# Head stacks from 32-row quadrants on the tensor engine, and one quarter of the maxima subtracted by the GpSimd engine

**Trace summary.** One profiled execution on the slowest core, in us unless ns is written; L12 is line 12 of the kernel. 1 busy time (PEld: TensorE's weight loads), 2 busy tenths in 40 slices (PEclk: granted clock), 3 DMA queues, 4 the chain that ended last, 5 costly groups with the idle time before them and its releaser, 6 DMA issues.

```text
span 147.5 us, 6505 instructions; the slowest of 8 cores (145.0 to 147.5 us)
## 1 busy us (share of the span) xinstructions
PE 127.8 (87%) x2967; PEld 109.9 (74%) x2967; DVE 120.8 (82%) x202; ACT 94.5 (64%) x127; POOL 21.9 (15%) x39
## 2 busy tenths in 40 slices
PE   0099977855999999997999999999999998997873
PEld 0079742543888989985998998999998886996563
DVE  5594769989867999999729999999999999942831
ACT  3039562892697799988916949949798557840040
POOL 8452174500000000000000000120000061000220
PEclk9999999999999999999779999999999999999999
DMA  5794098893640360045000000000000000000001
GB/s 106 158 249 125 2 263 212 238 279 81 119 99 4 76 136 12 4 99 114 9 4 4 4 4 0 4 7 4 4 18 4 4 4 4 10 17 0 4 0 36
DMA packets 17146, 9.32 MB, mean 63 GB/s; under 512 B 10840, under 2 KB 16608, under 8 KB 16992
## 3 DMA queue, kind: packets, MB, share of 16 engines
q1 hardware_dynamic: 17120, 8.92, 24.9%
HBM read 6.29 MB, written 2.64 MB: 61 GB/s over the span
## 4 chain that ended last, share of the span: by engine, by line
PE 67%; DVE 19%; issue 6%; ACT 3%; DMA 2%; POOL 1%; DVEq 0%; ACTq 0%; POOLq 0%
PE ps_s L424 12%; PE ps_s L417 9%; PE ps_x L466 6%; PE ps_x L487 6%; PE ps_x L446 5%; PE ps_x L438 4%; DVE k L956 4%; PE ps_s L552 3%; DVE q L956 3%; PE ps_s L429 3%; PE ps_x L561 2%; PE ps_s L466 2%; DMA weights<-x 2%; PE ps_x L539 2%; ACT weights L737 2%
## 5 line engine op out<-in xcount | busy, mean ns | idle before, releaser
L1012 DVE TENSOR_TENSOR weights<-weights,mb 128x2048 f32<-128x2048 f32 (+1 forms) x17 | 36.9, 2172 | 0.0
L737 ACT COPY weights<-ps_s 128x1024 f32<-128x1024 f32 x32 | 31.8, 1020 | 5.9 <-PE ps_s L424 5.1
L745 ACT ACTIVATE weights<-weights 128x2048 f32<-128x2048 f32 (+1 forms) x17 | 30.7, 1815 | 2.5 <-DVE weights L1012 2.3
L424 PE MATMUL ps_s<-qq,tr 128*128 128x32 bf16 x640 | 26.4, 194 | 1.0 <-issue 1.0
L417 PE MATMUL ps_s<-qh,k 128*128 128x64 bf16 x512 | 25.5, 193 | 0.4 <-ACT weights L737 0.4
L417 PEld LDWEIGHTS ps_s<-qh,k 128*128 128x128 bf16 x512 | 20.8, 98 | 3.6 <-ACT weights L737 1.2
L424 PEld LDWEIGHTS ps_s<-qq,tr 128*128 128x128 bf16 x640 | 22.4, 100 | 1.1 <-issue 1.1
L987 DVE TENSOR_TENSOR mtmp<-weights 128x1024 f32<-128x1024 f32 x15 | 18.3, 1218 | 2.2 <-ACT weights L737 2.1
L1266 POOL TENSOR_TENSOR rstd<-var,minus_half 128x1 f32<-128x1 f32 x4 | 2.2, 557 | 101.4 <-DVE var L1036 101.4
L751 ACT COPY mb<-ps_x 128x512 f32<-128x512 f32 x16 | 9.4, 590 | 11.0 <-PE ps_x L446 10.9
L1002 DVE TENSOR_REDUCE top<-ps_x 128x4 f32<-128x512 f32 x16 | 10.9, 682 | 4.0 <-PE ps_x L438 3.7
(11 more groups left out here) (135 smaller groups left out, 195.3 us busy)
## 6 DMA issues: line engine op xcount, KB each, us to landing
stack_q<-weights SPq DMA_DIRECT2D x6, 288.0 KB, 3.8
tv<-relv_ext SPq DMA_DIRECT2D x1, 1536.0 KB, 8.7
qq<-stack_q SPq DMA_DIRECT2D x6, 256.0 KB, 5.1
qh<-stack_q SPq DMA_DIRECT2D x6, 128.0 KB, 4.4
stack_q<-weights SPq DMA_DIRECT2D x3, 192.0 KB, 4.7
w_sb<-w SPq DMA_DIRECT2D x2, 256.0 KB, 4.5
weights<-stk SPq DMA_DIRECT2D x1, 512.0 KB, 7.0
cst_sb<-cst SPq DMA_DIRECT2D x1, 352.0 KB, 3.5
```

The lines of the kernel that those rows point to most:

```text
L424: mm = pe.matmul(cols[:, :, q:q + 2], tr[:, j0:j0 + P], qq[:, g % 2, :, UQ * j + q:UQ * j + q + 2], start=False, stop=(q == UQ - 2), skip_ ...
L737: act.copy(dst, src).then_inc(evacuated, 1)
L745: act.activation(v, v, ACT.Exp, scale=SCALE).then_inc(exped, 1)
L1012: dve.tensor_tensor(v, v, m, ALU.subtract).then_inc(shifted, 1)
```

**Starting point.**

- time, median of 3 runs (range): 149.32 us (147.62 to 149.81)
- profiled execution: its time, its span on the slowest core: 149.33 us, 147.5 us
- spans of the eight cores: 145.0 to 147.5 us
- busy, tensor engine matmuls / weight loads: 127.8 us (87%) / 109.9 us (74%)
- busy, vector engine: 120.8 us (82%)
- busy, scalar engine: 94.5 us (64%)
- busy, GpSimd engine: 21.9 us (15%)

**Computes.**

```python
x = x + 0.5 * ffn(layernorm(x), W1, b1, W2, b2)     # S = 512, D = 128, inner 512, relu
n = layernorm(x)                                    # 16 heads of 8
q, k, v = (n @ W.T + b).reshape(B, S, 16, 8).transpose(0, 2, 1, 3)   # for Wq, Wk, Wv
idx = clip(r[None, :] - r[:, None], -128, 128) + 128
scores = (einsum('bhqd,bhkd->bhqk', q, k) + einsum('bhqd,qkd->bhqk', q, rel_k[idx])) / sqrt(8)
w = softmax(scores, axis=-1)
out = einsum('bhqk,bhkd->bhqd', w, v) + einsum('bhqk,qkd->bhqd', w, rel_v[idx])
x = x + out @ Wo.T + bo
x = x + 0.5 * ffn(layernorm(x), W1, b1, W2, b2)
```

**Modification.** The spreading copies go. `stack_queries` and `stack_keys` take 32 rows (four heads of one part) straight from the split parts, one matmul for each quadrant, part and selection, and sum the three parts in PSUM; the selection matrices come from the host as bfloat16. The queries' casts and the keys' are shared by the scalar and the vector engine. The projection of queries 256 to 511 and that of the values move into the loop over units (`project_later_queries`, `project_values`, the second with its biases by matmuls of one row). The stacks of later queries go to DRAM in two portions. `shift` takes three of the four key chunks of a unit (for unit 15 all four, in two halves), and the GpSimd engine the fourth (`shift_rest`); `mb` has three buffers for two. The matmuls on zeros (`warm`) between split and scores go from 10, 8 and 3 to 3. The orders of calls on all engines are new. The core of the diff:

```diff
@@ tensor engine
-            def stack(n):
-                if n in BEFORE:
-                    pe.wait_ge(stack_act, BEFORE[n] + 1)
-                    at_least(pe, stack_dve, BEFORE[n] + 1 - Q_ROUNDS)
-                mats, width = stack_round(n)
-                for k, (mat, parts) in enumerate(mats):
-                    mm = pe.matmul(BANK_PAIRS[n][:, width * k:width * (k + 1)], stk_bf[0:PARTS * 32, mat, :], parts,
-                                   start=True, stop=True)
-                mm.then_inc(stacked, 1)
+            def stack_queries(i):
+                pe.wait_ge(q_part[i], 1)
+                for beta in range(4):
+                    for b in range(4):
+                        mm = pe.matmul(ps_x[:, 512 * b + P * beta:512 * b + P * beta + P],
+                                       stk_bf[32 * b:32 * b + 32, SEL_R + PARTS * beta + i, :], qp[32 * b:32 * b + 32, i, 0:P],
+                                       start=(i == 0 and beta == 0), stop=(i == PARTS - 1 and beta == 3), skip_group_check=True)
+                if i == PARTS - 1:
+                    mm.then_inc(q_stacked, 1)
+            def stack_keys(hf):
+                for i in range(PARTS):
+                    pe.wait_ge(k_part[i], hf + 1)
+                    for al in range(2):
+                        for b in range(4):
+                            mm = pe.matmul((ps_s, ps_x)[hf][:, 512 * b + HALF_S * al:512 * b + HALF_S * (al + 1)],
+                                           stk_bf[32 * b:32 * b + 32, SEL_K + PARTS * al + i, :],
+                                           kp[32 * b:32 * b + 32, i, HALF_S * hf:HALF_S * (hf + 1)],
+                                           start=(i == 0 and al == 0), stop=(i == PARTS - 1 and al == 1), skip_group_check=True)
+                mm.then_inc(k_stacked, 1)
+            def project_later_queries():
+                pe.matmul(ps_r[:, 0:HALF_S], wq_sb[:], xnT[1][:, HALF_S:S], start=True, stop=True).then_inc(later_q_done, 1)
+            def project_values():
+                pe.wait_ge(late_loaded, 16 * N_LATE)
+                pe.wait_ge(ones_made, 1)
+                for n in range(2):
+                    bank = ps_x[:, 512 * (2 + n):512 * (3 + n)]
+                    for c in range(NC):
+                        cols = bank[:, P * c:P * c + P]
+                        pe.matmul(cols, xnT[1][:, P * c:P * c + P], wv_sb[:], start=True, stop=False)
+                        mm = pe.matmul(cols, ones_row[:], bv_sb[0:1, :], start=False, stop=(n == 0))
+                        if n == 1:
+                            ends = relv_far[0:1, c // 2, :].unsqueeze(1).to_broadcast([1, H, HD])
+                            mm = pe.matmul(cols.rearrange("p (h d) -> p h d", d=HD), ones_row[:], ends, start=False, stop=True)
+                    mm.then_inc(v_done, 1)
...
-            warm(WARM_SPLIT, ps_x[:, 3 * 512:4 * 512])
-            pe.wait_ge(q_spread[0], 4 * PARTS)
-            for n in range(Q_ROUNDS):
-                stack(n)
+            for i in range(PARTS):
+                stack_queries(i)
+            pe.wait_ge(q_left, 1)
             pe.wait_ge(k_left, 2)
...
+            warm(WARM_SPLIT, ps_s[:, 0:S])
+            stack_keys(0)
+            pe.wait_ge(q_cast_act, 2)
+            pe.wait_ge(q_cast_dve, 2)
             pe.wait_ge(tr_step, TR_STEPS)
+            pe.wait_ge(k_cast_act, 1)
+            pe.wait_ge(k_cast_dve, 1)
             scores(0, (0, 1))
+            pe.wait_ge(q_cast_act, 4)
+            pe.wait_ge(q_cast_dve, 4)
+            stack_keys(1)
+            pe.wait_ge(k_cast_act, 2)
+            pe.wait_ge(k_cast_dve, 2)
             scores(0, (2, 3))
@@ vector engine
+            left_queries()
+            left_keys(0)
+            lower_queries()
+            lower_keys(0)
+            left_keys(1)
+            query_casts(QUERY_HALVES[0])
+            key_cast(0)
+            lower_keys(1)
+            query_casts(QUERY_HALVES[1])
+            key_cast(1)
...
-            def shift(u, parts=(slice(0, NC),)):
+            def shift(u, chunks=slice(0, NC - 1)):
...
@@ GpSimd engine
+            def shift_rest(u):
+                g, j = divmod(u, UPG)
+                pool.wait_ge(max_copied, u + 1)
+                v = w[g % W_BUFS][:, NC - 1, :, UQ * j:UQ * j + UQ]
+                m = mb[u % MB_BUFS][:].rearrange("p (h q) -> p h q", h=H)
+                pool.tensor_tensor(v, v, m, ALU.subtract).then_inc(rest_shifted, 1)
@@ scalar engine, exponent(u)
                 act.wait_ge(shifted, u + 1 + second)
+                if u < UNITS - 1:
+                    act.wait_ge(rest_shifted, u + 1)
```

More of the change, by code:

```diff
@@ L105, in stack_constants @@
     p, r = np.arange(P)[:, None], np.arange(P)[None, :]
-    i, head, hp, pair = p // 32, (p % 32) // HD, r // HALF, np.array(PAIRS)[r % NP]
+    head, hp, pair = p % 32 // HD, r // HALF, np.array(PAIRS)[r % NP]
     same_d = p % HD == (r % HALF) // NP
-    mats = [same_d & (head == 2 * al + hp) & (pair[:, :, operand] == i) for operand in (1, 0) for al in range(2)]
-    mats += [same_d & (head == beta) & (pair[:, :, 0] == i) for beta in range(4)]
-    return np.ascontiguousarray(np.concatenate(mats, axis=1).astype(np.float32))
+    mats = [same_d & (head == 2 * al + hp) & (pair[:, :, 1] == i) for al in range(2) for i in range(PARTS)]
+    mats += [same_d & (head == beta) & (pair[:, :, 0] == i) for beta in range(4) for i in range(PARTS)]
+    one = np.where(np.concatenate(mats, axis=1), 0x3F80, 0).astype(np.uint16)
+    return np.ascontiguousarray(one).view(np.float32)
 CW = small_constants().shape[1]
@@ L182, in build @@
         top = [sb(f"top{i}", [P, UPG]) for i in range(2)]
-        mb = [sb(f"mb{i}", [P, COLS]) for i in range(2)]
+        mb = [sb(f"mb{i}", [P, COLS]) for i in range(MB_BUFS)]
         rown = sb("rown", [P, H, HALF])
@@ L190, in build @@
         xn4 = [w[0][:, 0, NC * i:NC * i + NC, :] for i in range(2)]
-        xnT = [w[0][:, 1 + i, 0:NC, :].rearrange("p m t -> p (m t)") for i in range(2)]
+        xnT = [w[0][:, 1, 0:NC, :].rearrange("p m t -> p (m t)"), xn2T[:]]
         hT = w[0][:, 3].rearrange("p (i m) t -> p i (m t)", m=NC)
@@ L240, in build @@
         half_made, xb_made, x1_made, x1_biased = sem("half_made"), sem("xb_made"), sem("x1_made"), sem("x1_biased")
-        stk_cast = sem("stk_cast")
-        k_done, q_done, v_done = sem("k_done"), sem("q_done"), sem("v_done")
+        q_done, k_done, later_q_done, v_done = sem("q_done"), sem("k_done"), sem("later_q_done"), sem("v_done")
         k_part, q_part = [[sem(f"{n}_part{i}") for i in range(PARTS)] for n in "kq"]
[L244 to L249, removed]
+        k_left, q_left, later_q, later_q_left = sem("k_left"), sem("q_left"), sem("later_q"), sem("later_q_left")
+        q_low, even_odd = sem("q_low"), [sem("even_odd1"), sem("even_odd2")]
+        tr_step, ones_made = sem("tr_step"), sem("ones_made")
+        q_stacked, k_stacked = sem("q_stacked"), sem("k_stacked")
+        q_cast_act, q_cast_dve, k_cast_act, k_cast_dve = sem("q_cast_act"), sem("q_cast_dve"), sem("k_cast_act"), sem("k_cast_dve")
         v_laid = [sem("v_pad_laid"), sem("v_far_laid")]
@@ L328, in build, with cast_queries @@
[L328 to L333, removed]
+        LATER = [slice(P, 2 * P), slice(2 * P, S)]
+        N_STORED = 16 * 3 * PARTS
+        def cast_queries(copy, share, of_heads, q):
+            rows = slice(HALF * share, HALF * share + HALF)
+            src = ps_x[rows].rearrange("r (h q) -> r h q", h=H)[:, :, q]
+            if of_heads:
+                return copy(qh[rows, 0, :, q].rearrange("r (a hp) q -> r hp a q", hp=2)[:, share],
+                            src.rearrange("r (a hp) q -> r hp a q", hp=2)[:, share])
+            return copy(qq[rows, 0, :, q].rearrange("r h (q two) -> r two h q", two=2)[:, share],
+                        src.rearrange("r h (q two) -> r two h q", two=2)[:, share])
@@ new lines, in build, with cast_keys, load_queries @@
+        QUERY_HALVES = [slice(0, HALF), slice(HALF, P)]
+        def cast_keys(copy, share, hf):
+            bank = (ps_s, ps_x)[hf][:, 1024 * share:1024 * share + 1024]
+            return copy(k2[:, 4 * share:4 * share + 4, HALF_S * hf:HALF_S * (hf + 1)],
+                        bank.rearrange("p (a s) -> p a s", a=4))
+        def load_queries(sp, g):
+            q = slice(P * g, P * g + P)
+            for hp in range(2):
+                rows = slice(HALF * hp, HALF * hp + HALF)
+                sp.dma_start(qh[rows, g % 2].rearrange("r (a hp) q -> r hp a q", hp=2)[:, hp],
+                             stack_q[0].rearrange("(a hp) d c s -> hp (d c) a s", hp=2)[hp][:, :, q]
+                             ).then_inc(q_ready[g], 16)
+                sp.dma_start(qq[rows, g % 2], stack_q[1 + hp].rearrange("h d c s -> (d c) h s")[:, :, q]
+                             ).then_inc(q_ready[g], 16)
@@ L355, in _ @@
             sp.dma_start(tv[:], bass.AP(relv_ext.tensor, 0, [[HD, P], [1, TVW * HD]])).then_inc(tv_loaded, 16)
```

(296 more changed lines are left out.)

335 lines of the change are left out of this document (133 added, 202 removed).

**Effect.** Run time went up by 7.0%.

The changed kernel takes 159.12 us (median of 4 runs, 158.5 to 159.38), the kernel before 148.63 us (4 runs): 1.070 times as long, 95% interval 1.060 to 1.080. The profiled execution took 158.94 us, its span on the slowest core is 157.2 us (147.5 before).

The account below looks back on a forecast made before the run. The prediction took the tensor engine as waiting for spreading copies from 19 to 37 us, then nearly full, the vector engine beside it from 90 us. 149.3 - 5 + 2.6 - 2 = 144.9 us; predicted 145.0 us, range 140.5 to 148.8.

Parts of the forecast that it names:

- The values' projection at 2.6 us: In the loop, the tensor engine gets 20 float32 matmuls for the values, at 1.06 us for 8 about 2.6 us more.
- The 2 us from the vector engine's relief: Late in the loop, the vector engine's subtraction falls by a quarter, 8.6 us in all, of which only 2 us count.
- 1.3 us for its quarter: In the loop, the GpSimd engine needs some 1.3 us for its quarter of the subtraction, within a unit's time.
- The prediction's own way of missing: Row quadrants don't overlap, operand stage saves only 1 us; GpSimd slows the vector engine on shared memory, no 2 us: 150.9 us.
- The operand stage: Before the loop, copies go and stacking quadrants may overlap; second-half scores start at 33 us, not 37.97 us: 5 us saved.
- -5 + 2.6 - 2: Whole kernel: operand stage saves 5 us, values' matmuls add 2.6 us, lighter vector subtraction saves 2 us, from 149.3 us.

**Why the prediction was wrong.**

The main cause of the slower kernel is the projection of the values, moved into the loop with its biases as one-row matmuls that alternate with matmuls of 128 rows. It holds the tensor engine 9.3 us while the vector and the scalar engine idle 8.6 us each. Left without the one-row matmuls (so without the values' biases) the kernel took 151.0 us for 159.1; with all 20 matmuls, but the one-row ones behind the others, 153.5 us.

**The values' projection at 2.6 us: the term that failed.** The prediction took 20 matmuls at 1.06 us for 8. Those 8 are records, and a float32 matmul is two of them (4 chunks of the projection, 8 records), so the same line gives 5.3 us; sorted by shape the 20 measured 4.8 us. And the rate of like matmuls in a row was not the rate of the new order: at the full clock 0.41 us from start to start when 128-row and one-row matmuls alternate, 0.24 us when they stand in two rows of their own. In the end the clock fell to half for the rest of the block: its last six matmuls took 3.75 us, the six before them 2.16 us. That makes 9.3 us. The Trainium skill, "TensorEngine Tiling (Array Packing)", Key Properties, says that a change of tiling mode, not of the tile alone, drains the engine. It gives no price, and no row here shows which mode a one-row matmul takes; that a drain is what makes 0.41 us out of 0.24 is not shown, and no run here separates it from weight loads that no longer overlap.

**The block was charged as tensor engine work alone.** The prediction added its 2.6 us to the sum and priced no wait behind it. It stood between the unit's maxima and the turn that the vector engine waits for, so the whole block became idle time of the vector and the scalar engine too: the step from unit 3's to unit 4's copied maxima grew from 5.0 to 12.8 us. With the eight 128-row matmuls alone in that place the step took 4.3 us, so the place is not the loss by itself.

**The 2 us from the vector engine's relief: wrong in sign.** The prediction gave the GpSimd engine 1.3 us for its quarter, beside the vector engine. The two take turns. A timeline of the changed kernel shows both cases, first the vector engine ahead, then the GpSimd engine:

```profile
94.36 1.76 DVE L1059 TENSOR_TENSOR weights<-weights,mb 128x1536 f32<-128x1536 f32 x1
...
94.40 2.86 POOL L1317 TENSOR_TENSOR weights<-weights,mb 128x512 f32<-128x512 f32 x1 [4.22 <-ACT mb L769]
...
78.46 1.28 POOL L1317 TENSOR_TENSOR weights<-weights,mb 128x512 f32<-128x512 f32 x1 [4.56 <-ACT mb L769]
...
78.69 2.68 DVE L1059 TENSOR_TENSOR weights<-weights,mb 128x1536 f32<-128x1536 f32 x1
```

Whichever starts second takes 2.7 to 2.9 us, about 1.76 + 1.1, where the whole subtraction took the vector engine 2.30 us alone. So the exponential, which waits for both, starts later (the scalar engine idled 12.2 us ahead of the exponentials, most of it behind the GpSimd engine, where it was 2.5 us before), and other vector work is caught too: the maxima over pairs rose from 1.22 to 1.35 us in the mean, 2.29 us in the worst case. That one left the tensor engine waiting 2.0 us up to 51.6 us; its clock was at a mean of 0.66 in the 5 us behind. Put into the kernel before alone, the share cost 2.6 us (150.6 against 148.0 us); taken out of the changed kernel, it gave back 2.7 us. The Trainium skill, "SBUF — State Buffer", Who interferes with whom, states this: a vector instruction with two inputs in SBUF contends with a GpSimd instruction that reads SBUF, and the second to issue waits. The trace agrees (2.86 us for the GpSimd instruction that started behind the vector engine's 1.76, 1.28 us for the one that started ahead). The prediction's own way of missing named a slowing on shared memory but priced it only as a gain that doesn't come.

**The operand stage: right.** The prediction took the scores' second half to start at 33 us if row quadrants overlap partly; it started at 32.0 us, and 48 stacking matmuls took 0.85 us, 18 ns each, against 67 ns each for those of 96 rows. But a start isn't an end: 6.0 us at the scores were 2.5 us at the first copied maxima on the two slowest cores, 3.9 us in the medians of eight cores. The new order puts more scores ahead of the first turn (12 key chunks for 10), and on the slowest core the clock was at 0.50 from 30 to 36 us, behind waits for the casts. On a core of the same execution whose clock stayed at 1.00 there, the first copied maxima came 2.0 us earlier (41.43 for 43.45 us).

The sum of the prediction was -5 + 2.6 - 2. Read from the copies of the maxima on the slowest cores it was -2.5 (start), +2.6 (units 0 to 3, where the share of the subtraction is what was undone to get 12.5 us again), +7.8 (the projection), and +0.9 twice in the rest, 9.7 us between the two spans; in the medians of the eight cores -3.9, +2.6, +7.7, +2.9 and +1.6. With both causes undone the kernel took 147.9 us in one execution, level with before, although its start was still early: there, on four cores, the first copied maxima stood at 41.0 to 42.7 us for 45.9 to 47.7 before. What the stacks won is lost again behind unit 4, 62.5 us to unit 15 for a median of 60.0 and 23.0 us from there to the end for 21.4. The remaining matmuls of the values don't stand in that stretch, and their own step is shorter than before (4.3 for 5.0 us). So this third loss lies in the new orders of calls, or in other work that moved with them; which, was not tried.

**What to carry to other kernels.**

Before moving matmuls into a loop, count them in the trace's records of the same type, and ask which engines stand behind them in order. Put matmuls of like shape in a row: the same 20 took 4.8 us sorted and 9.3 us alternating, about 1.6 us of it by the half clock (3.75 us less 2.16 us for six matmuls). Work handed from the vector to the GpSimd engine pays only where the vector engine meanwhile does what doesn't collide with it; a share of the same two-input operation at the same moment came out slower than one engine alone. Compare milestones on several cores: the slowest core before and the slowest after here differed also by a stretch of low clock that the seven other cores before did not have.

**What the hardware showed that was not expected.**

The tensor engine's granted clock fell to half while the engine was busy without a gap: at 63.7 us, 5.4 us into the block of alternating matmuls; from 63.7 to 68.2 us it was 0.50 on all eight cores. With the one-row matmuls behind it was 1.00 through the block on the slowest core and a mean of 0.62 in the 4.5 us after it; without one-row matmuls it was 1.00 from 57 to 69 us on all eight cores. So in these runs the fall went with the one-row matmuls. A wait shortly before isn't needed for it: with the quarter given back to the vector engine, a core that read 1.00 from 27 to 57 us, its last wait of the tensor engine over at 47.9 us, read 0.51 from 57 us on, 3.6 us into the block. One-row matmuls aren't needed either: the slowest core of the kernel before, which has none, read a mean of 0.69 from 72.0 to 77.5 us, 2 us behind a gap of 1.0 us. Four matmuls of 32 rows side by side came out at 18 ns each, nearly a quarter of the 67 ns of one with 96 rows.
